# Latent stage of a decoder kernel: chunk turns, weight splits and the first pair's queries in another order

### What does this kernel compute?

```python
q_a = hidden_states @ q_a_w.T                       # 384 wide
q = rmsnorm(q_a, q_a_ln_w) @ q_b_w.T                # 16 heads x (128 + 64)
ckv_full = hidden_states @ kv_a_w.T                 # 128 + 64 wide
ckv, k_pe_raw = (ckv_full[..., :128], ckv_full[..., 128:])
kv = rmsnorm(ckv, kv_a_ln_w) @ kv_b_w.T
q_pe = q_pe * cos + rotate_half(q_pe) * sin
k_pe = k_pe * cos + rotate_half(k_pe) * sin
```

### What does the change do?

ScalarE turns the three query chunks of the batch before ahead of its wait for the rotated keys, and VectorE subtracts them ahead of the rotated keys' low part. In the last batch VectorE splits the two folded weights ahead of the rotation and the rotary weights behind it. TensorE makes the two first queries behind the third and fourth row tile, and ScalarE and VectorE take them up later. The chunks of the last batch go to other banks, so that TensorE needs no wait for the query to be read.

```diff
--- before.py
+++ after.py
@@ -162,7 +162,7 @@
         LAST = B - 1
         CHUNKS = KQ + 1
         PRODUCTS = 2 + KD
-        last_banks = [*turned, product[0]]
+        last_banks = [turned[0], turned[2], product[0], product[1]]
         fold_bank = turned[1:]
         query_bank = turned[1]
 
@@ -248,25 +248,25 @@
                     roots(b - 1, 1)
                     values(b - 1)
                 square(b, 0)
+                if b:
+                    turns(b - 1, range(KQ))
                 act.wait_ge(rot_ready, b + 1)
                 nc.scalar.activation(g.kr_hi[:, bass.ts(b, S)], rot[:], ACT.Copy).then_inc(rot_hi_ready, 1)
                 square(b, 1)
                 roots(b, 0)
-                if b:
-                    turns(b - 1, range(KQ))
                 if b == LAST:
                     square(b, 2)
                 if b:
                     turns(b - 1, (KQ,))
                 if b < LAST:
                     tokens(b + 1)
+            square(LAST, 3)
+            roots(LAST, 1)
+            act.wait_ge(g.front_mm, 4)
+            nc.scalar.activation(g.q_hi[:], query_bank[:], ACT.Copy).then_inc(g.q_hi_ready, 1)
             act.wait_ge(g.rope_turned, 1)
             nc.scalar.activation(g.qr[0:64, 0, :], rot[0:64, :], ACT.Copy)
             nc.scalar.activation(g.qr[64:P, 1, :], rot[64:P, :], ACT.Copy).then_inc(g.rope_hi, 1)
-            act.wait_ge(g.front_mm, 4)
-            nc.scalar.activation(g.q_hi[:], query_bank[:], ACT.Copy).then_inc(g.q_hi_ready, 1)
-            square(LAST, 3)
-            roots(LAST, 1)
             values(LAST)
             turns(LAST, range(CHUNKS), last_banks)
 
@@ -322,6 +322,11 @@
                     norm(2)
                     norm(3)
                     dve.wait_ge(rot_split, b)
+                if b == LAST:
+                    for a in range(2):
+                        dve.wait_ge(g.front_mm, a + 1)
+                        split_columns(nc, dve, g, g.wq_hi[:, a], g.wq_lo[:, a],
+                                      fold_bank[a][:, 0:KQ * KL].rearrange("p (c n) -> p c n", c=KQ), a + 1, g.wq_ready)
                 dve.wait_ge(rot_mm, b + 1)
                 rotate(rotary, rot_read)
                 if b == 0:
@@ -329,20 +334,12 @@
                     nc.vector.tensor_copy(g.mask[:], g.mask_raw[:, 0:P])
                 if b == LAST:
                     dve.wait_ge(g.rope_in, 16)
-                    split_columns(nc, dve, g, g.wr_hi, g.wr_lo, g.raw_r, 1, g.wr_ready)
-                    for a in range(2):
-                        dve.wait_ge(g.front_mm, a + 1)
-                        split_columns(nc, dve, g, g.wq_hi[:, a], g.wq_lo[:, a],
-                                      fold_bank[a][:, 0:KQ * KL].rearrange("p (c n) -> p c n", c=KQ), a + 2, g.wq_ready)
+                    split_columns(nc, dve, g, g.wr_hi, g.wr_lo, g.raw_r, 3, g.wr_ready)
+                if b:
+                    turns(b - 1, range(KQ))
                 dve.wait_ge(rot_hi_ready, b + 1)
                 nc.vector.tensor_tensor(g.kr_lo[:, bass.ts(b, S)], rot[:], g.kr_hi[:, bass.ts(b, S)].bitcast(F32),
                                         ALU.subtract).then_inc(rot_split, 1)
-                if b:
-                    turns(b - 1, range(KQ))
-                if b == LAST:
-                    dve.wait_ge(rot_split, B)
-                    dve.wait_ge(g.front_mm, 3)
-                    rotate(rotary, g.rope_read)
                 factors(b, 0)
                 if b:
                     turns(b - 1, (KQ,))
@@ -357,11 +354,14 @@
                 norm(1)
                 if b < LAST:
                     token(b + 1, 3)
-            dve.wait_ge(g.q_hi_ready, 1)
-            nc.vector.tensor_tensor(g.q_lo[:], query_bank[:], g.q_hi[:].bitcast(F32), ALU.subtract).then_inc(g.q_ready, 1)
+            dve.wait_ge(rot_split, B)
+            dve.wait_ge(g.front_mm, 3)
+            rotate(rotary, g.rope_read)
             factors(LAST, 1)
             norm(2)
             norm(3)
+            dve.wait_ge(g.q_hi_ready, 1)
+            nc.vector.tensor_tensor(g.q_lo[:], query_bank[:], g.q_hi[:].bitcast(F32), ALU.subtract).then_inc(g.q_ready, 1)
             turns(LAST, range(CHUNKS), last_banks)
 
         @block.gpsimd
@@ -445,18 +445,18 @@
                     for c in range(KQ):
                         turn(c, turned, range(QB)).then_inc(turn_mm, 1)
                 if b == LAST:
-                    pe.wait_ge(rot_read, B)
-                    pe.wait_ge(g.wr_ready, 1)
-                    first_query(rotary, g.wr_hi, g.wr_lo)
                     for k in range(KD):
                         last = multiply(2, k)
                     last.then_inc(lat_mm, 1)
                     key_turn(b - 1)
-                    pe.wait_ge(turn_lo, CHUNKS * (b - 1) + 2)
-                    first_query(query_bank, g.wq_hi[:, 0], g.wq_lo[:, 0])
                     for k in range(KD):
                         last = multiply(3, k)
                     last.then_inc(lat_mm, 1)
+                    pe.wait_ge(rot_read, B)
+                    pe.wait_ge(g.wr_ready, 1)
+                    first_query(rotary, g.wr_hi, g.wr_lo)
+                    pe.wait_ge(turn_lo, CHUNKS * (b - 1) + 2)
+                    first_query(query_bank, g.wq_hi[:, 0], g.wq_lo[:, 0])
                 else:
                     for k in range(KD):
                         multiply(2, k)
@@ -464,7 +464,6 @@
                         if k == 0 and b:
                             key_turn(b - 1)
             pe.wait_ge(turn_lo, CHUNKS * LAST)
-            pe.wait_ge(g.q_ready, 1)
             pe.wait_ge(normed, QB * LAST + 2)
             for c in range(CHUNKS):
                 turn(c, last_banks, (0, 1))
```

### What did one profiled run look like?

The page is one execution under the profiler, slowest core; times in us unless marked ns, Lnnn a source line. Parts: engine busy times, 40 slices in busy tenths (PEclk is TensorE's granted clock), DMA queues, the critical chain, the costliest instruction groups (busy, mean ns, idle before and its releaser), DMA issues.

```text
span 2101.7 us, 27440 instructions
## 1 busy us (share of the span) xinstructions
PE 1999.5 (95%) x9824; PEld 1650.5 (79%) x9824; DVE 1334.3 (63%) x2831; ACT 804.8 (38%) x1748; POOL 675.4 (32%) x550
## 2 busy tenths in 40 slices
PE   8799999999999999966799999999999999999997
PEld 6688888888888888854588787778877788888886
DVE  5677777777777777778763445534367745555456
ACT  5444444444444444435333132313323433333332
POOL 1122222111111111102331133123304576667772
PEclk9899999999999999987899999999999999999999
DMA  6000000000000000030211222021202011111101
GB/s 213 27 13 15 13 14 12 14 12 14 12 14 12 14 12 1 1 121 0 91 43 38 81 70 71 11 70 60 71 21 80 18 43 41 61 61 60 61 21 40
DMA packets 63962, 86.61 MB, mean 41 GB/s; under 512 B 16128, under 2 KB 28288, under 8 KB 63872
## 3 DMA queue, kind: packets, MB, share of 16 engines
q1 hardware_dynamic: 50560, 82.27, 11.4%
q10 hardware_dynamic: 13312, 3.15, 0.8%
HBM read 78.07 MB, written 4.19 MB: 39 GB/s over the span
## 4 chain that ended last, share of the span: by engine, by line
PE 43%; DVE 6%; ACT 1%; ACTq 1%; issue 1%; DMA 0%; DVEq 0%
PE ring_bank L91 12%; PE ring_bank L92 12%; PE ring_bank L93 12%; PE side_bank L93 2%; PE side_bank L91 2%; PE side_bank L92 2%; ACTq L1873 1%; DVE ring_bank L2229 1%; ACT h_hi L1921 1%; DVE h_lo L2231 1%; DVE late_amax L2053 1%; PE side_bank L1607 0%; DVE res L1003 0%; DMA late_quantised_t<-late_quantised_rows 0%; PE side_bank L1659 0%
## 5 line engine op out<-in xcount | busy, mean ns | idle before, releaser
L951 POOL TENSOR_TENSOR qrot_swapped<-qrot_swapped,sin 128x512 f32<-128x512 f32 x31 | 40.2, 1298 | 580.0 <-DVE qrot_swapped L844 580.0
L91 PE MATMUL ring_bank<-hi_down,h_hi 128*128 128x512 f32 x512 | 203.3, 397 | 11.8 <-DVE h_lo L2231 11.8
L2265 DVE SCALAR_TENSOR_TENSOR res<-ring_bank,weight,res 128x512 f32<-128x512 f32 x128 | 92.3, 748 | 186.2 <-PE ring_bank L93 186.1
L93 PE MATMUL ring_bank<-hi_down,h_lo 128*128 128x512 f32 x512 | 201.6, 394 | 0.0
L786 ACT ACTIVATE probs<-score_bank,neg_max 128x512 f32<-128x512 f32 (+3 forms) x256 | 132.7, 526 | 173.2 <-DVE neg_max L861 173.2
L2394 POOL TENSOR_TENSOR lo_gate<-raw_gate,hi_gate 128x512 fp32r<-128x512 f32 x36 | 47.0, 1304 | 391.2 <-ACT hi_gate L1834 389.2
L91 PE MATMUL ring_bank<-xt_hi,hi_gate 128*128 128x512 f32 x372 | 150.1, 404 | 1.4 <-DVE xt_lo L2149 1.4
L2229 DVE TENSOR_TENSOR ring_bank<-ring_bank,silu 128x512 f32<-128x512 f32 x72 | 50.1, 696 | 157.1 <-ACT silu L1919 156.9
L92 PE MATMUL ring_bank<-xt_lo,hi_gate 128*128 128x512 f32 x372 | 146.3, 393 | 0.0
L93 PE MATMUL ring_bank<-xt_hi,lo_gate 128*128 128x512 f32 x372 | 146.2, 393 | 0.0
L1919 ACT ACTIVATE silu<-ring_bank 128x512 f32<-128x512 f32 x72 | 43.0, 598 | 242.1 <-PE ring_bank L93 224.2
(11 more groups left out here) (464 smaller groups left out, 5768.8 us busy)
## 6 DMA issues: line engine op xcount, KB each, us to landing
raw_gate<-in_w_g SPq DMA_DIRECT2D x16, 1024.0 KB, 5.2
raw_up<-in_w_u SPq DMA_DIRECT2D x16, 1024.0 KB, 7.6
raw_down<-in_w_d SPq DMA_DIRECT2D x16, 1024.0 KB, 5.2
res<-in_x SPq DMA_DIRECT2D x4, 1024.0 KB, 8.8
raw_o<-in_w_o_t SPq DMA_DIRECT2D x8, 512.0 KB, 4.0
out_y<-res SPq DMA_DIRECT2D x8, 512.0 KB, 2.9
x_t<-in_x_t SPq DMA_DIRECT2D x3, 1024.0 KB, 5.8
raw_q<-in_wq_nope SPq DMA_DIRECT2D x8, 384.0 KB, 3.2
```

What stands on the lines that cost most here:

```text
L91: nc.tensor.matmul(out, w_hi, x_hi, start=start, stop=False)
L93: return nc.tensor.matmul(out, w_lo, x_hi, start=False, stop=stop)
L951: nc.gpsimd.tensor_tensor(rot_swapped[:], rot_swapped[:], g.sin[:], ALU.mult).then_inc(rope_swapped, 1)
L2265: nc.vector.scalar_tensor_tensor(row, down[t][:], weight[:, u * QB + t, e:e + 1], row, ALU.mult, ALU.add).then_inc(down_added, 1)
```

### How long did it take before?

| | us |
|---|---|
| median of 3 runs | 2102.68 (2101.21 to 2104.87) |
| the profiled execution: its time, its span | 2103.57, 2101.7 |
| busy in the span: TensorE, VectorE, ScalarE, GpSimd | 1999.5, 1334.3, 804.8, 675.4 |

### Did it help?

Change in run time: -0.50%.

| | before | after |
|---|---|---|
| median, us | 2103.00 (2101.21 to 2105.64, 5 runs) | 2093.01 (2092.78 to 2094.72, 5 runs) |
| ratio after / before | | 0.9950, 95% interval 0.9939 to 0.9962 |
| span of the profiled execution, us | 2101.7 | 2090.9 |
| first score matmul starts at, us | 93.03 | 84.61 |

What follows compares the result with a forecast made beforehand. The prediction took TensorE to bound the latent stage except where it waits, the last engine ending it. Terms -2.5 - 4.3 - 2.6 - 2.0 + 1.6 + 1.9 = -7.9 us gave 2094.8 us, range 2090.5 to 2099.0.

Steps and rivals of the forecast that it cites:

- Key turns of the two middle batches: Latent stage, two middle batches: TensorE's waits of 0.91 and 1.64 us for qn_lo go, minus 2.5 us.
- The wait for the folded weights' split: Last batch: twelve transposes no longer wait 4.30 us for wq_lo, minus 4.3 us.
- The half clock: Last batch, 71 to 76 us: TensorE's clock at about half speed behind the idle stretch is taken back, minus 2.6 us.
- A new wait at the last key turn: Last batch: rotary weights' split (2.41 + 1.78 us) now precedes the chunks' splits, so TensorE waits about 1.6 us: plus 1.6.
- The wait for the latent: Late in the latent stage: TensorE's 3.01 us wait shrinks to about 1, filled by both first queries, minus 2 us.
- A longer gap before the scores: End of the latent stage: the later rotary query makes the gap 4.9 us instead of 2.99, plus 1.9.
- The half clock behind the gap: After the gap before the scores: TensorE's half clock stays as before, no term in the sum.

### Why was the prediction right, with terms that failed?

The main cause: VectorE splits the two folded weights ahead of the rotation, so TensorE no longer waits 4.3 us for them in the last batch and keeps its full clock behind that point; with these splits put back the kernel took 2100.53 us, against 2104.20 of the kernel before on that chip, and 6.3 of the 10.0 us were gone. The splits do this without a new wait only because the first queries moved behind the row tiles: with the queries put back TensorE waited 2.15 us for the rotary weights' split, and the kernel took 2098.28. The parts, each as the median's distance from the kernel before on its chip, and from the second batch's first transposes to the first and the second head's scores:

| kernel | median less before, us | to the first scores, us | to the second head's scores, us |
|---|---|---|---|
| before | 0 | 61.73 | 70.81 |
| chunk turns alone | -2.7 | 58.32 | 68.45 |
| turns and query move (splits put back) | -3.7 | 58.02 | 67.01 |
| turns and splits (queries put back) | -5.9 | 54.70 | 64.38 |
| all three (the change) | -10.0 | 52.18 | 61.15 |

The last column less its first row gives -2.4, -3.8, -6.4 and -9.7, within about 0.5 us of the medians: what the stage saves up to the second head's scores reaches the end. That they agree so closely is in part luck, since the profiled execution of the turns alone was the slowest of its ten runs (2103.34 us) and that of the splits put back the fastest of its ten (2098.69). Next to the turns, the splits alone bring 3.2 us and the query move alone 1.0, which is not clear of noise (ten runs of 2099.66 to 2103.34 us and ten of 2098.69 to 2103.65), but both together 7.3. To the first scores it is 3.6, 0.3 and 6.1: together 2.2 us more than each by itself, about the 2.15 us wait that the splits alone leave.

Term by term:

- **Key turns of the two middle batches, forecast -2.5: held.** ScalarE turned the chunks only after a wait for GpSimd's rotation. From the transposes to the key turn the batches took 3.78 and 4.50 us, now 2.71 and 2.70: 2.9 less. The turns alone made the kernel 2.7 us faster.
- **The wait for the folded weights' split, forecast -4.3: held.** 4.30 us before, none after. With the splits alone put back it was 4.17 us.
- **The half clock, forecast -2.6: held here, and it varies.** The mean clock from 60 to 80 us was 0.97 and 0.69 before, which is 6.8 us at 1.2 GHz, some 1.6 of them still inside the wait; it is 1.00 and 1.00 after. From the transposes to the key turn the last batch took 8.59 us before (71.05 to 79.64). The same work at full clock, with the first queries put back, took 8.47 (64.65 to 73.12), of which 2.15 were a wait, so the half clock cost 2.3. With the splits put back a wait of nearly the same length (4.17 us) came with 0.96 and 0.87, only 3.4 us at 1.2 GHz, and the clock cost 1.6 there.
- **A new wait at the last key turn, forecast +1.6: failed.** The step was the size of VectorE's queue, for which the rotary weights' split was taken at its old 2.41 + 1.78 us. It took 1.74 + 1.79. Its first part had run beside two GpSimd instructions (62.90 to 65.45 us), and now runs beside one (65.11 to 66.38). The first chunk was split when TensorE came: the key turn starts 0.29 us behind the last matmul's start, where matmuls follow each other at 0.23. The shorter split explains 0.66 of the 1.6; the forecast gave no working for the rest, so where that 0.9 went wrong stays open.
- **The wait for the latent, forecast -2: failed.** It is 3.01 us before and after, by two different chains, so the equal length is chance. Before, the squares of the last row tile could only begin when its matmuls ended, just ahead of the transposes. After, the roots are ready at 73.8 us, but VectorE first waits for the rotary query's matmuls and rotates it, and two of the small steps behind that run beside GpSimd at 1.29 and 1.11 us instead of 0.16. With that rotation put behind the normalisation the wait was gone.
- **A longer gap before the scores, forecast +1.9: failed.** From the last transposes to the first score it is 4.09 us before and 4.08 after. As the wait for the latent had stayed, VectorE's last chunk, behind that wait, and GpSimd's chain ended together in the changed kernel, at 84.14 and 84.09 us. With the rotary query's rotation put behind the normalisation the wait was gone, the gap was 7.62 us and the kernel 2.6 us slower than the change (7.4 instead of 10.0 below before). GpSimd's chain behind that rotation, ScalarE's copies included, took 7.9 us in both (76.14 to 84.09, and 76.98 to 84.90): here it sets the end of the stage, and what the wait for the latent loses the gap gains.

The last instructions of GpSimd and of VectorE in this stage of the changed kernel:

```profile
82.82 1.27 POOL L377 TENSOR_TENSOR val_lo<-latent,val_hi 128x512 fp32r<-128x512 f32 x1
...
83.46 0.68 DVE L297 TENSOR_TENSOR key_lo<-latent_bank,key_hi 128x512 fp32r<-128x512 f32 x1
```

The two last failures cancel (-2.0 + 1.9), and not by luck alone: the forecast had the stage end with GpSimd's chain, and only divided the idle time ahead of that end wrongly between the wait and the gap. The key turn's +1.6, which did not come, is what remains: -7.9 - 1.6 = -9.5, and the stretch to the first score is 9.55 us shorter. The sum was right in its main terms: measured, they are 2.9 for the key turns, 4.3 for the wait and 2.3 for the clock. The half clock behind the gap stayed, as forecast (6.8 us at 1.2 GHz before and after). The forecast missed why the queries' move matters: with the queries between the row tiles TensorE met the rotary weights' split, now the last one, with a wait of 2.15 us.

VectorE's small steps beside GpSimd in the changed kernel (start us, us):

```profile
75.95 0.16 DVE L283 RECIPROCAL rstd<-rms 128x4 f32<-128x4 f32 x1
76.14 1.29 DVE L284 SCALAR_TENSOR_TENSOR newton<-rstd 128x4 f32<-128x4 f32 x1
77.47 0.16 DVE L285 SCALAR_TENSOR_TENSOR newton<-ms,newton 128x4 f32<-128x4 f32 x1
77.67 1.11 DVE L286 SCALAR_TENSOR_TENSOR rstd<-newton,rstd 128x4 f32<-128x4 f32 x1
```

GpSimd multiplies and adds from 76.14 to 78.76 us. Two of the four steps take 1.29 and 1.11 us in that time; the third starts between two GpSimd instructions, and it and the first take 0.16. For the first two row tiles, with GpSimd idle (70.81 to 71.56 us), each of the four takes 0.16 or 0.17. In the kernel before, the scaling of three blocks took 2.41 us from SBUF beside GpSimd's value split and the sine part of its rotation, and 0.85 from PSUM with GpSimd idle. That it is GpSimd, and not SBUF by itself, shows in the attention that follows in the changed kernel: the scaling of a head's probabilities, from SBUF, takes 1.27 or 1.28 us six times with GpSimd idle and 1.71 to 2.14 us six times beside it (90 to 240 us). Of the folded weights' splits from PSUM in the changed kernel one second part runs beside GpSimd's value split (61.16 to 62.46 us) and the other with GpSimd idle; both take 0.87. Not every step from SBUF is slowed: later in the kernel a product of two SBUF tiles (`other_up`) takes 0.69 us alone and 1.19 to 1.24 beside GpSimd, while the attention's reciprocal of the row sums, with one input in SBUF, takes 0.17 either way.

The Trainium skill's page GPSIMD Engine Reference, in 1. Specifications, says that GpSimd shares its SBUF interfaces with VectorE, and contends with VectorE instructions in a two-port mode or with two SBUF inputs. The small steps that are slowed have two inputs in SBUF (the first of them reads one tile twice), so this trace agrees with the rule (0.16 against 1.29 and 1.11 us). The scalings from SBUF have one tensor input, so they fall under it only in a two-port mode, and that they ran in one no trace here shows.

### What carries over to other kernels?

When an engine's queue feeds several consumers, order it by who is waited for first, and move the consumer of what comes last at the same time: here the order alone brought 3.2 us, the consumer's move alone 1.0 (within the noise), and both 7.3. The idle time ahead of a stage's last work and the gap behind it can hang on one chain; find the engine that ends the stage before counting on either. Where there is a choice, put VectorE steps that read PSUM beside GpSimd's work, and scalings from SBUF and steps with two inputs in SBUF where GpSimd is idle: of those shown here the former kept their time (0.87 us) and the latter took 1.3 times as long or more.

### What was not expected of the hardware?

Waits of nearly one length came with half clocks of different length: 4.30 us with 6.8 us at 1.2 GHz in the kernel before, 4.17 us with 3.4 us with the splits put back, and 4.18 us with 3.4 us with the chunk turns alone. By the mean clock of each microsecond the clock fell inside the wait in the first, and 0.8 and 0.1 us after TensorE had begun again in the other two. At the stage's end the stretch at 1.2 GHz was 6.8 us in the kernel before, in the changed kernel (0.66 from 80 to 90 us) and with the splits put back. It was 10.2 us with the turns alone, with the queries put back, and with the rotation put behind (0.56 and 0.93 from 80 to 100 us), where it adds to the loss: 1.4 us to the first scores, 2.6 to the second head's. These are single profiled executions, and what sets the length stays open.
